# A graph kernel's prologue: raw rows are turned and projected, the layer norm's mean goes into the weights and its scale onto the projected rows

### Which function is being tuned?

```python
def _layernorm(x, axis=-1, eps=1e-05):
    m = jnp.mean(x, axis=axis, keepdims=True)
    v = jnp.var(x, axis=axis, keepdims=True)
    return (x - m) / jnp.sqrt(v + eps)

def _L0_gnn_ref(x, edge_vals, Wp, bp, W1, b1, W2, b2, src, dst):
    h = jax.nn.relu(x @ Wp.T + bp)             # 6250 x 128
    hp = h ** 2
    msgs = edge_vals[:, None] * hp[src]        # 106250 edges, sorted by dst
    agg = jax.ops.segment_sum(msgs, dst, num_segments=N) ** 0.5
    return h @ W1.T + b1 + agg @ W2.T + b2

x = x + _L0_gnn_ref(_layernorm(x), edge_weight, ...)
x = x + _L0_ffn_ref(_layernorm(x)[None], ...)[0]   # attention over 131072 other edges, 4 experts
```

### Which lines change?

The three edge arrays come turned from the host, two of them straight into `g_cols`; of the destinations the old form is loaded too, for each group's lowest and widest value. The weights lose their column mean, which equals subtracting each row's mean ahead of the projection. Raw rows are turned as each group lands, and the projected rows, after they are turned back, are multiplied by 1/deviation and get the bias on VectorE; ScalarE then does ReLU and square. `h` is kept as rows, so the base outputs turn it, two tiles at a time, in the gather stage. ScalarE copies both halves of the turned rows.

```diff
+            sp.dma_start(wp_sb[:, :, :], WpT...).then_inc(wp_in, 16)
             sp.dma_start(g_dst[0:GG, :], gdst).then_inc(ge_in, 16)
             for g in range(NG):
-                ... .then_inc(x_ld[0 if g < X_FIRST else 1], 16)
+                ... .then_inc(x_in[g], 16)
+            sp.dma_start(g_cols[:, 0, :].bitcast(I32), gsrcT).then_inc(cols_in, 16)
+            sp.dma_start(g_cols[:, 2, :], gwT).then_inc(cols_in, 16)
+            sp.dma_start(g_dstT, gdstT).then_inc(rel_in, 16)
...
 # GpSimd
-            with pool.Fori(0, NG) as g:
-                pool.wait_ge(h_ev, g + 1)
-                pool.tensor_copy(hT[:, bass.ds(g * GN, GN)], h_now).then_inc(hT_cp, 1)
...
 # ScalarE
             def keep_rows(g):
                 act.wait_ge(tp_done, g + 1)
                 after(act, h_mm, g)
-                nc.scalar.activation(xnT[:, 0, :]..., flat[:, 0:GN]..., ACT.Copy).then_inc(tp_ev, 1)
+                for k in range(KD):
+                    op = nc.scalar.activation(xnT[:, k, :], flat[:, 1024 * k:1024 * k + GN], ACT.Copy)
+                op.then_inc(tp_ev, 1)
+            def keep_z(g):
+                act.wait_ge(h_mm, g + 1)
+                after(act, hb_mm, g)
+                nc.scalar.activation(z_now..., ps[:, 4:6, 0:HN], ACT.Copy).then_inc(z_ev, 1)
             def squares(g):
-                act.wait_ge(hb_mm, g + 1)
+                act.wait_ge(hb_v, g + 1)
+                group = h_all[:, g * GT:(g + 1) * GT, :].rearrange("p t f -> p (t f)")
+                nc.scalar.activation(group, group, ACT.Relu).then_inc(h_rl, 1)
+                act.wait_ge(h_rl, g + 1)
                 after(act, hp_out, 16 * g)
-                nc.scalar.activation(hp_sb..., flat[:, 6 * 512:6 * 512 + GN], ACT.Square).then_inc(hb_ev, 1)
+                nc.scalar.activation(hp_sb..., group, ACT.Square).then_inc(hb_ev, 1)
+            deviations_x(0)
+            keep_rows(0)
+            for g in range(NG):
+                keep_z(g)
+                if g + 1 < NG:
+                    keep_rows(g + 1)
+                    deviations_x(g + 1)
+                squares(g)
...
 # TensorE
-            (24 transposes of the edge lists)
-            pe.wait_ge(par_in, 16 * N_PAR)
+            pe.wait_ge(wp_in, 16)
+            for k in range(KD):
+                mm = nc.tensor.matmul(ps[:, 4, 0:P], ones[:, :], wp_sb[:, k, :], start=(k == 0), stop=(k == KD - 1))
+            mm.then_inc(wp_mm, 1)
+            def turn_rows(g):
+                pe.wait_ge(x_in[g], 16)
+                after(pe, tp_ev, g)
+                (14 transposes of x_all)
             def project(g):
-                pe.wait_ge(tp_ev, 2 * g + 2)
+                pe.wait_ge(tp_ev, g + 1)
             def turn_back(g):
-                pe.wait_ge(h_ev, g + 1)
-                after(pe, hb_ev, g)
+                pe.wait_ge(z_ev, g + 1)
+                after(pe, hb_v, g)
...
+            for g in range(1, NG):
+                project(g)
+                if g + 1 < NG:
+                    turn_rows(g + 1)
+                turn_back(g)
...
+            def turn_h(p):                       # gather stage; keep_h on ScalarE copies it out
+                after(pe, bs_ev, p)
+                for t in pair_tiles(p):
+                    mm = nc.tensor.transpose(ps[:, 5, t % 2 * P:(t % 2 + 1) * P], h_all[:, t, :], ident[:, :])
+                mm.then_inc(ht_tp, 1)
...
 # VectorE
+            dve.wait_ge(wp_mm, 1)
+            step(*[V.scalar_tensor_tensor(out=wp_sb[:, k, :], in0=ps[:, 4, 0:P], scalar=-1.0 / D, in1=wp_sb[:, k, :],
+                                          op0=ALU.mult, op1=ALU.add) for k in range(KD)])
-            (normalize: 7 tensor_scalar of 128x256 a group; keep_rows: one copy of 128x896 a group)
+            def scaled(g):
+                dve.wait_ge(hb_mm, g + 1)
+                for t in range(GT):
+                    op = V.scalar_tensor_tensor(out=h_all[:, g * GT + t, :], in0=ps[:, 6 + t // 4, ...],
+                                                scalar=rs_x[:, g * GT + t:g * GT + t + 1], in1=bp_sb[:, :],
+                                                op0=ALU.mult, op1=ALU.add)
+                op.then_inc(hb_v, 1)
+            for g in range(NG):
+                scaled(g)
+                if g + 1 < NG:
+                    group_scale(g + 1)
+                if g + 2 < NG:
+                    group_stats(g + 2)
+            step(V.tensor_copy(relT, g_dstT...))
+            step(V.tensor_tensor(relT, relT, bc(base_all...), ALU.subtract))
```

More of the change, by code:

```diff
@@ L30 @@
 NG = NT // GT
-X_FIRST = 3
 GN = GT * P
@@ L74, with gnn_ffn @@
 HIST_CH = 16
-def gnn_ffn(nc, x, gsrc, gdst, gw, WpT, bp, W1T, b1, W2T, b2, Wgat, att_src, att_dst, b_gat,
+def gnn_ffn(nc, x, gsrcT, gdst, gdstT, gwT, WpT, bp, W1T, b1, W2T, b2, Wgat, att_src, att_dst, b_gat,
             ln_gamma, ln_beta, mW1, mb1, mW2, mb2, fsrc, fdst, out, debug):
@@ L112, in gnn_ffn @@
         x_all = big_x[:, :].rearrange("p (t d) -> p t d", d=D)
-        hT = big_h[:, 0:NP]
+        h_all = big_h[:, 0:NP].rearrange("p (t f) -> p t f", f=P)
         aggT = big_h[:, NP:2 * NP + P]
@@ L116, in gnn_ffn @@
         xn_u = ring[:, :].rearrange("p (u t d) -> p u t d", u=4, d=D)
-        xn_s = [ring[:, i * GT * D:(i + 1) * GT * D].rearrange("p (t d) -> p t d", d=D) for i in range(2)]
         g_ring = ring[:, 0:2 * EGN].rearrange("p (h j f) -> p h j f", h=2, j=ET)
@@ L127, in gnn_ffn @@
         e_dst = carve(big_t, 3 * FC, FC).bitcast(I32)
-        g_src = carve(big_t, 4 * FC, EGN).bitcast(I32)
         g_dst = carve(big_t, 5 * FC, EGN).bitcast(I32)
-        g_w = carve(big_t, 6 * FC, EGN)
-        g_srcf = carve(big_t, 7 * FC, EGN)
+        g_dstT = carve(big_t, 4 * FC, GG * ET).bitcast(I32)
         g_dstf = carve(big_t, 8 * FC, EGN)
@@ L140, in gnn_ffn @@
         b12 = carve(big_t, 6 * FC, 2 * D)[0:1].rearrange("p (s d) -> p s d", s=2)
+        hTb = carve(big_t, 9 * FC + 2 * D, 2 * P)
         bT = carve(big_t, 9 * FC, 2 * D).rearrange("p (t k n) -> p t k n", t=2, k=KD)
@@ L204, in gnn_ffn @@
         wp_sb = sb("wp_sb", [P, KD, P])
-        bp_sb = sb("bp_sb", [P, 1])
+        bp_sb = sb("bp_sb", [P, P])
         w1_sb = sb("w1_sb", [P, D])
@@ L220, in gnn_ffn @@
         wT = g_cols[:, 2, :].rearrange("p (g j) -> p g j", j=ET)
-        h_now = carve(big_t, 9 * FC, GN)
+        z_now = carve(big_t, 9 * FC, GN)
         roots_of = [g_cols[:, :, :].rearrange("p a n -> p (a n)")[:, i * GN:(i + 1) * GN].rearrange("p (t n) -> p t n", n=P)
@@ L265, in gnn_ffn @@
         high_ps = [ps[:, 7, :], ps[:, 2, :]]
-        x_ld = [sem(f"x_ld{i}") for i in range(2)]
-        clear, hT_cp = sem("clear"), sem("hT_cp")
+        x_in = [sem(f"x_in{g}") for g in range(NG)]
+        clear, wp_in, bp_in, wp_mm, wp_rdy = sem("clear"), sem("wp_in"), sem("bp_in"), sem("wp_mm"), sem("wp_rdy")
         par_in, ge_in, fe_in = sem("par_in"), sem("ge_in"), sem("fe_in")
         pool_c, dv, consts = sem("pool_c"), sem("dv"), sem("consts")
-        ln_mv, ln_sd, ln_xn = sem("ln_mv"), sem("ln_sd"), sem("ln_xn")
+        ln_mv, ln_sd = sem("ln_mv"), sem("ln_sd")
         tp_done, tp_ev = sem("tp_done"), sem("tp_ev")
-        h_mm, h_ev, hb_mm, hb_ev, hp_out = sem("h_mm"), sem("h_ev"), sem("hb_mm"), sem("hb_ev"), sem("hp_out")
-        cols_ev = sem("cols_ev")
+        h_mm, z_ev, hb_mm, hb_v, h_rl, hb_ev, hp_out = (sem("h_mm"), sem("z_ev"), sem("hb_mm"), sem("hb_v"), sem("h_rl"),
+                                                        sem("hb_ev"), sem("hp_out"))
+        cols_in, rel_in, ht_tp, ht_ev = sem("cols_in"), sem("rel_in"), sem("ht_tp"), sem("ht_ev")
         rel_rdy, ge_tp, ge_ev = sem("rel_rdy"), sem("ge_tp"), sem("ge_ev")
@@ L324, in gnn_ffn @@
         block = ctx.enter_context(nc.Block())
-        N_PAR = 12
+        N_PAR = 10
         @block.sync
         def _(sp):
-            sp.dma_start(g_src[0:GG, :], gsrc).then_inc(ge_in, 16)
+            sp.dma_start(wp_sb[:, :, :], WpT.rearrange("(k p) f -> p k f", p=P)).then_inc(wp_in, 16)
             sp.dma_start(g_dst[0:GG, :], gdst).then_inc(ge_in, 16)
-            sp.dma_start(g_w[0:GG, :], gw).then_inc(ge_in, 16)
             for g in range(NG):
                 sp.dma_start(x_all[:, g * GT:(g + 1) * GT, :],
[L335 to L338, removed]
+                             x[g * GN:(g + 1) * GN, :].rearrange("(t p) d -> p t d", p=P)).then_inc(x_in[g], 16)
+                if g == 0:
+                    sp.dma_start(bp_sb[:, :], bp.partition_broadcast(P)).then_inc(bp_in, 16)
+            sp.dma_start(g_cols[:, 0, :].bitcast(I32), gsrcT).then_inc(cols_in, 16)
+            sp.dma_start(g_cols[:, 2, :], gwT).then_inc(cols_in, 16)
+            sp.dma_start(g_dstT, gdstT).then_inc(rel_in, 16)
             sp.dma_start(w1_sb[:, :], W1T).then_inc(par_in, 16)
@@ L359, in _ @@
                          no_edge[:, :].unsqueeze(1).broadcast_to([P, NT, CR])).then_inc(zero_out, 16)
-            sp.wait_ge(cols_ev, 3)
```

(166 more changed lines are left out.)

### Where does the old version spend its time?

How to read it: one execution, slowest core, us unless ns; L and a number is a source line. 1 busy time by engine, 2 the same in 40 slices (tenths; PEclk the granted TensorE clock), 3 DMA queues, 4 the chain that set the end, 5 groups by cost and what they waited for, 6 DMA issues and landing times.

```text
span 2430.2 us, 23609 instructions
## 1 busy us (share of the span) xinstructions
PE 1519.5 (63%) x6750; PEld 1091.1 (45%) x6750; DVE 1188.1 (49%) x3519; ACT 357.4 (15%) x573; POOL 1672.0 (69%) x1750
## 2 busy tenths in 40 slices
PE   3665555665444455533789999999768787865000
PEld 2454444554444445533655566656435454543000
DVE  8476657676679898842752121212121212121498
ACT  2200000000000000000343232323122222221000
POOL 1477777777777777777477777777777777777520
PEclk8766666656556666655889999999979898987555
DMA  8131111111122222111442222222212221222856
GB/s 219 58 99 51 53 53 50 53 51 52 53 61 56 54 55 62 53 52 50 92 138 47 53 47 53 50 50 53 47 23 47 53 46 23 47 53 47 244 207 218
DMA packets 144584, 174.50 MB, mean 72 GB/s; under 512 B 61232, under 2 KB 113468, under 8 KB 144375
## 3 DMA queue, kind: packets, MB, share of 16 engines
q0 software_dynamic: 55424, 65.19, 12.6%
q1 hardware_dynamic: 76139, 76.27, 10.0%
q10 hardware_dynamic: 12940, 32.09, 3.9%
HBM read 114.64 MB, written 59.31 MB: 72 GB/s over the span
## 4 chain that ended last, share of the span: by engine, by line
POOL 66%; issue 23%; DVE 6%; PE 2%; SPq 1%; DMA 1%; DVEq 0%; ACT 0%; POOLq 0%; ACTq 0%
POOL ring L482 33%; POOL big_h L523 31%; DVE big_x L1622 3%; POOL adst_edge L513 2%; PE ps L772 1%; SPq L334 1%; PE ps L916 1%; POOL big_h L543 1%; PE ps L762 0%; DVE st L1045 0%; DMA big_h<-carry_tab 0%; DVE big_t L1081 0%; DVEq L1622 0%; DMA carry_tab<-big_h,carry_idx 0%; DVE ring L1072 0%
## 5 line engine op out<-in xcount | busy, mean ns | idle before, releaser
L482 POOL DMA_INDIRECT ring<-hp_tab,g_cols x832 | 794.5, 955 | 270.6 <-issue 265.7
L523 POOL DMA_INDIRECT big_h<-src_tab,s_src x800 | 765.3, 957 | 243.8 <-issue 243.8
L846 PE MATMUL ps<-ring 128*128 128x128 f32 x1664 | 377.7, 419 | 492.9 <-issue 379.9
L846 PEld LDWEIGHTS ps<-ring 128*128 128x128 f32 x1664 | 352.3, 322 | 510.7 <-issue 472.8
L951 PE MATMUL ps<-big_t,big_x 128*128 (+1 forms) x896 | 382.9, 585 | 135.7 <-ACT big_x L671 126.5
L963 PE MATMUL ps<-big_x 128*112 128x256 f32 x1792 | 440.5, 389 | 10.2 <-ACT big_x L671 10.2
L1454 DVE TENSOR_TENSOR big_h<-big_h 128x128 f32<-128x128 f32 x25 | 8.0, 321 | 791.3 <-DMA big_h<-src_tab,s_src 791.3
L963 PEld LDWEIGHTS ps<-big_x 128*112 128x112 f32 x1792 | 304.5, 177 | 104.2 <-issue 21.1
L951 PEld LDWEIGHTS ps<-big_t,big_x 128*128 128x128 f32 x896 | 179.5, 206 | 307.3 <-issue 229.8
L1135 DVE TENSOR_SCALAR ring<-iota_row,g_cols 128x128 f32<-128x128 f32 x832 | 224.0, 367 | 1.6 <-issue 1.0
L671 ACT ACTIVATE big_x<-ps,b1m 128x448 f32<-128x448 f32 x224 | 134.1, 634 | 126.7 <-PE ps L951 126.4
(11 more groups left out here) (297 smaller groups left out, 1192.8 us busy)
## 6 DMA issues: line engine op xcount, KB each, us to landing
y_tab<-ring ACTq DMA_DIRECT2D x14, 1792.0 KB, 7.6
big_t<-y_tab SPq DMA_DIRECT2D x9, 2048.0 KB, 10.3
ring<-hp_tab,g_cols POOLq DMA_INDIRECT x832
big_h<-src_tab,s_src POOLq DMA_INDIRECT x800
rec_tab<-big_h SPq DMA_DIRECT2D x25, 384.0 KB
big_x<-x SPq DMA_DIRECT2D x7, 896.0 KB, 11.8
big_x<-x_tab SPq DMA_DIRECT2D x1, 6272.0 KB, 21.5
ring<-y_tab SPq DMA_DIRECT2D x3, 2048.0 KB, 10.3
```

The source lines that it names most:

```text
L482: pool.indirect_dma_start(out=g_ring[:, g % 2, j, :], out_offset=None, in_=hp_tab, in_offset=bass.IndirectOffsetOnAxis(ap=srcT[:, g, j:j + ...
L523: pool.indirect_dma_start(out=rec_in[:, s, j, :], out_offset=None, in_=src_tab, in_offset=bass.IndirectOffsetOnAxis(ap=s_src[:, c * CH + j ...
L846: mm = nc.tensor.matmul(ps[:, s, 0:P], g_ring[:, s, j, :], oh_ring[:, s, j, :], start=(j == 0), stop=(j == ET - 1))
```

### How fast was the old version?

| | before |
|---|---|
| time of the profiled execution | 2432.0 us |
| span | 2430.2 us |
| GpSimd's share of the chain that ended last | 66% |
| first statistics of x start (they wait for three groups of x) | 17.0 us |
| first transpose of an edge list: in the stretch | 10 to 20 us |
| last parameter of the first list lands | 30.7 us |
| mean granted TensorE clock, 20 to 30 us and 30 to 40 us | 0.60, 0.54 |
| the same, 70 to 80 us and 80 to 94 us | 1.00, 0.87 |
| first gather of `hp_tab` starts | 94.2 us |

### What was expected?

GpSimd's 832 gathers, waiting for the stored squared table, bound the kernel: first projection 15 us, last ending near 64, tail about 10, gathers near 74, 20 us earlier; with 2 us allowed for delays, 2414 us, range 2403 to 2425.

### Did it help?

New time over old: 0.9961, so close to no change.

| | before | after |
|---|---|---|
| time, median | 2432.09 us (8 runs, 2427.84 to 2434.49) | 2422.30 us (8 runs, 2419.82 to 2424.33) |
| ratio | 1 | 0.9961, 95% interval 0.995 to 0.9971 |
| span of the profiled execution | 2430.2 us | 2422.6 us |
| first gather of `hp_tab` starts | 94.2 us | 84.7 us |

A forecast was written before the change was run, and what follows sets the result against it.

The forecast's parts named there:

- That the whole shift reaches the end: Gather start to kernel end: all of the gathers' earlier start, 20 us, was expected to reach the end.
- First projection at 15 us: Start of kernel: first turn begins at about 10 us, takes 3.2 us, then two ScalarE copies, 1.8 us.
- The store of each group: Store of the squared table: counted only in the tail of about 10 us, not in the group cycles.
- The later cycles and the tail: Groups after the first: about 6.8 us each, last projection ending near 64 us; then a tail of about 10 us.
- VectorE's scaling: Within each group's cycle: seven operations at about 0.31 us, 2.2 us, fitting under the cycle.
- The first cycle's size: First group's cycle at the low clock: about 11.5 us, from 6.3 + 3.2 + 1.8.
- The other side, 2438 us if the clock stays low: TensorE's clock low throughout: cycles 11.4 us, gathers near 100 us, about 2438 us; no own chance, slower overall 0.02.

The follow-up runs named there:

- the kernel with all but the raw rows: Kernel before, plus projection weights and bias loaded first on their own semaphore and edge lists turned by the host; rows normalized and turned as before: 2424.42 us, ratio 0.9971.
- the weights first: Kernel before, with the projection's weights and bias loaded ahead of everything else on a semaphore of their own: 2428.95 us, ratio 0.9983.

### Why was the prediction right on the time and wrong in two steps?

The forecast was 2414 us (2403 to 2425), and 2422.30 us was measured. The side was right, but the gain was 9.8 us and not 18. That the time lies inside the range is in part luck: nothing in the sum stood for the two steps that failed, and the range was wide enough to hold them.

**Main cause of the gain.** GpSimd's 832 gathers set the pace, and they can't start before the squared table is stored. They start at 84.7 us in place of 94.2, 9.5 us earlier, and the kernel is 9.8 us faster. Taken apart: the old kernel with only the weights and bias loaded ahead of x started its gathers at 90.8 us (2428.95 us); with the edge lists turned by the host as well, at 87.5 us (2424.42 us); the whole change, at 84.7 us (2422.30 us). Most of the gain, 6.7 of 9.5 us, thus comes from the order of the loads and from edge lists that no longer have to be loaded ahead of x and turned on the chip; the raw rows, with the start on one group of x in place of three, add only 2.9 us.

**That the whole shift reaches the end: right.** Over the kernel before, the whole change and the two versions of it that start earlier, gathers at 94.2, 84.7, 79.4 and 72.9 us went with gains of 0, 9.8, 16.3 and 20.2 us; the shifts are 9.5, 14.8 and 21.3 us. The gathers' idle time by issue is 265.8 us after and 265.7 us before: the extra turns of h in the gather stage cost GpSimd nothing.

**First projection at 15 us: wrong, 21.0 us.** The step was one turn and, right behind it, two copies. The turn began at 9.9 us and ended at 13.1, close to the forecast. Then ScalarE didn't copy: in its program the first group's deviations stand ahead of the copies, and they waited until 17.6 us for VectorE's statistics, which themselves stood behind the edge groups' lowest and widest values. The sum took each engine's work as if it started when its data came, and left out the order in which one engine's program waits. With these copies put ahead of the deviations, the first projection started at 16.3 us.

**The store of each group: a step that was left out.** The sum of the forecast had the store only in the tail. The second group's squares go into the buffer that the first store reads; the first store was ready at 35.7 us and left at 43.1, because SyncE's in-order queue was issuing three fills of HBM tables and a bias (5.72 us for the second fill, 7.16 us for the bias). ScalarE idled 7.0 us, and TensorE behind it. In the kernel before, the first store left at 46.5 us, after that stretch, so its trace showed no such wait: the queue's limit lay just in front of the work that was to come earlier. The timeline of the kernel before, 16 to 62 us:

```profile
35.68 7.88 SPq L361 DMA_DIRECT2D big_t<-b  x1
...
46.48 7.32 SPq L366 DMA_DIRECT2D hp_tab<-hp_sb  x2
```

**The two limits hide each other.** With the first copies alone put ahead of the deviations the kernel took 2422.25 us, the same as the change, and the gathers started at 84.2 us. With the three fills alone put behind the stores it took 2415.02 us, gathers at 79.4 us. With both it took 2411.15 us and the gathers started at 72.9 us, where 74 had been forecast. So the two omissions account for the missing 10.7 us: taking both away gave 11.7. That 72.9 comes so near to 74 is partly luck, as errors cancel: the first projection came 1.3 us late and the second cycle took 8.4 us, not 6.8, but the first cycle took 8.5 us, not 11.5.

**The later cycles and the tail: right.** A group was forecast at 6.8 us and took 6.62 us from the fifth projection on (the second cycle took 8.4 us, the third, with the wait for the store, 12.7, the fourth 7.4); VectorE's scaling, 2.2 us in the sum, took 1.90 us and stayed under it, with ReLU and square. From the end of the last projection to the first gather 10 us were forecast, and 9.9 us measured (74.73 to 84.67). The first cycle's size was off: it was forecast at 11.5 us with everything at the low clock and took 8.8 us; only the first projection was slow, 5.3 us, and the turn behind it took 1.7 us, not 3.2.

**The other side, 2438 us if the clock stays low:** it didn't come. The first, third and fourth projections were slow, 5.3, 5.0 and 4.0 us, and the other four took 3.27 us each; the third ended at 43.1 us, while ScalarE still waited for the store, and so cost nothing. TensorE's granted clock over 20 to 40 us was 0.97, against 0.57 before, where it had little to do.

What stays open: the kernel with all but the raw rows and the whole change differ by 2.1 us in median, and their intervals (0.9959 to 0.9983, 0.995 to 0.9971) overlap. That the raw rows pay in the change as it was made rests on the start of the gathers alone, each read from one execution. With both limits gone, the gathers of the form with raw rows start 14.6 us ahead of the kernel that has all but the raw rows. That kernel was not tried with the fills late, but it waited only 0.6 us for a store. How much of the 2.9 or the 14.6 us is the raw rows themselves, and how much is starting on one group of x, is not shown: no run normalized as before and started on one group.

### What carries over to other kernels?

When a stage is pulled forward, write down for every engine and DMA queue that it uses what stands ahead of it in that program, with times. A wait that isn't in the old trace can sit a few microseconds in front of the old start, as the store queue did here. And when two limits lie close together, removing one may show nothing: try them alone and together before a step is called worthless.

Look at the plain part of a change first. Loading in the order of use, and leaving transposes that the host can do to the host, brought 6.7 of the 9.5 us of the change as it was made; the new algebra of the layer norm paid well only once the fills and the first copies were out of its way.

### What did the runs show of the hardware?

- A small DMA can take long to issue when large ones were issued just ahead of it on the same queue. In the changed kernel a fill of 2 MB took 0.66 us to issue, but behind it a fill of 30 KB took 5.72 us, and the 1 KB bias load 7.16 us; with the fills moved behind the stores that load took 0.29 us. At the time of the long issues the core moved 322 GB/s (30 to 40 us). The Trainium skill, page "DMA: Bandwidth & Descriptors", section "Issuing engines are not separate DMA queues", says that the sequencer's time to initiate a DMA "is usually small relative to the DMA itself". Here it wasn't, and the measurement decides: the 5.72 us were half of the small fill's 11.2 us from issue to landing. The Trainium skill, page "Perfetto Trace Analysis", section "DMA Optimizations", suggests one issuing engine for loads and another for stores. No run here shows that; putting the fills behind the stores was enough.
- A stall of ScalarE went with a loss of TensorE's speed as well. In the kernel with the first copies moved alone, after TensorE had waited 9.5 us for ScalarE, the turn back took 1.76 us and the projection 4.22 us, in place of 0.98 and 3.27. The stretch of 40 to 60 us in that kernel, and then in the one with the fills moved too (us, busy of PE, PEld, DVE, ACT, POOL, clock, DMA share, GB/s):

```profile
40.00:60.00 20.00, 10.57 (x42) 6.91 (x43) 8.24 (x34) 9.62 (x13) 0.00 (x0) 0.74 0.52 97
```

```profile
40.00:60.00 20.00, 16.84 (x88) 11.46 (x88) 15.06 (x68) 14.20 (x18) 0.00 (x0) 1.00 0.23 69
```

- The granted clock differs, 0.74 against 1.00 of full speed; 1.00 is the level of 2.4 GHz, and a mean below it holds time at the level of 1.2 GHz. The row of a stretch doesn't show every slow matmul: in the changed kernel the granted clock over 20 to 30 us was 1.00, and the first projection, from 21.0 us, took 5.3 us. Why is open.
- ScalarE's first copy brings a table load of 1.28 us when it is the engine's first function. With the copies ahead of the deviations it stood in the path (13.2 to 14.4 us), and a second one came ahead of the deviations. With the deviations ahead there was one load up to 95 us (17.6 to 18.9 us).
- Executions of one kernel spread over about 10 us (2424.62 to 2434.30 us with the weights first). In the slowest of these the time was lost behind the first gather, which started at 90.8 us: from there to the end it took 2341.7 us, the profiled executions of the other seven kernels 2332.6 to 2337.9 us. So a few microseconds are read better from that start than from one execution's time.
